# Positional sines by angle addition, loads in order of need, rotation tables moved, and a hint on the loops' closing branch

**Profiler page.** The page is one execution under the profiler, slowest core; times in us unless marked ns, Lnnn a source line. Parts: engine busy times, 40 slices in busy tenths (PEclk is TensorE's granted clock), DMA queues, the critical chain, the costliest instruction groups (busy, mean ns, idle before and its releaser), DMA issues.

```text
span 2667.9 us, 46774 instructions
## 1 busy us (share of the span) xinstructions
PE 2175.1 (82%) x17520; PEld 1235.2 (46%) x17520; DVE 1967.1 (74%) x4192; ACT 1435.0 (54%) x2637; POOL 584.0 (22%) x400
## 2 busy tenths in 40 slices
PE   3799689878779959988779977997877995898777
PEld 3667312354647712246465741225564672223645
DVE  4865789678675589967777469967877657996677
ACT  1234267674733427766653335777473342776755
POOL 0062100124134200040405320004312531003050
PEclk9999779989879969999888987998987996999889
DMA  4000200011000020010100021001100003001010
GB/s 151 0 1 1 72 26 10 15 23 30 15 10 1 2 83 18 10 30 5 31 21 1 1 60 31 18 6 31 24 15 18 1 1 84 18 10 29 7 30 21
DMA packets 58920, 63.92 MB, mean 24 GB/s; under 512 B 17136, under 2 KB 44080, under 8 KB 58160
## 3 DMA queue, kind: packets, MB, share of 16 engines
q1 hardware_dynamic: 55480, 57.77, 8.6%
q10 hardware_dynamic: 3192, 2.90, 0.3%
HBM read 25.19 MB, written 15.01 MB: 15 GB/s over the span
## 4 chain that ended last, share of the span: by engine, by line
PE 47%; DVE 28%; ACT 14%; issue 6%; DMA 2%; SPq 2%; POOL 0%; DVEq 0%; ACTq 0%; POOLq 0%
PE PS L1350 44%; DVE arena L1105 10%; ACT arena L715 7%; DVE arena L1204 2%; ACT arena L658 1%; PE PS L1675 1%; DVE tmp L1179 1%; DVE s_at L1179 1%; DVE arena L1172 1%; PE PS L1368 1%; DMA tmp<-xf 1%; ACT tmp L669 1%; DVE arena L1291 1%; SPq L329 1%; ACT arena L723 1%
## 5 line engine op out<-in xcount | busy, mean ns | idle before, releaser
L1350 PE MATMUL PS<-arena 128*32 128x256 f32 (+4 forms) x10240 | 807.7, 349 | 132.7 <-DVE arena L1105 50.1
L1105 DVE TENSOR_REDUCE arena<-PS 128x1 f32<-128x512 f32 x1024 | 640.5, 685 | 41.1 <-PE PS L1350 41.1
L658 ACT ACTIVATE arena<-PS 128x1024 f32<-128x1024 f32 x512 | 517.9, 1028 | 174.1 <-PE PS L1350 173.0
L1350 PEld LDWEIGHTS PS<-arena 128*32 128x32 f32 (+4 forms) x10240 | 309.2, 121 | 626.0 <-DVE arena L1105 265.6
L610 ACT ACTIVATE arena<-PS 128x512 f32<-128x512 f32 x256 | 150.8, 597 | 244.2 <-PE PS L1350 244.0
L1350 PEld LDWEIGHTS PS<-w2e,arena 128*128 128x128 f32 x2048 | 246.0, 192 | 50.6 <-issue 49.8
L1350 PE MATMUL PS<-w2e,arena 128*128 128x128 f32 x2048 | 247.7, 275 | 0.3
L715 ACT ACTIVATE arena<-PS,arena 128x128 f32<-128x128 f32 x512 | 230.9, 546 | 22.3 <-DVE arena L1241 20.9
L1068 DVE TENSOR_TENSOR arena<-PS,arena 128x512 f32<-128x512 f32 x128 | 86.2, 689 | 208.5 <-PE PS L1350 208.1
L1350 PE MATMUL PS<-wqkv,arena 128*128 128x512 f32 x384 | 179.4, 607 | 25.5 <-ACT arena L697 21.7
L465 POOL TENSOR_TENSOR zz<-zz,arena 128x512 f32<-128x512 f32 x104 | 135.4, 1302 | 265.4 <-DVE arena L1068 236.6
(11 more groups left out here) (301 smaller groups left out, 3435.3 us busy)
## 6 DMA issues: line engine op xcount, KB each, us to landing
arena<-arena SPq DMA_DIRECT2D x120, 128.0 KB, 2.3
scr_q<-arena SPq DMA_DIRECT2D x40, 128.0 KB, 2.5
scr_k<-arena SPq DMA_DIRECT2D x40, 128.0 KB, 2.4
arena<-scr_k SPq DMA_DIRECT2D x24, 200.0 KB
arena<-scr_q SPq DMA_DIRECT2D x24, 192.0 KB
x_in<-in_x SPq DMA_DIRECT2D x5, 512.0 KB, 4.0
out_x<-tmp SPq DMA_DIRECT2D x4, 512.0 KB, 3.9
wqkv<-in_wqkv SPq DMA_DIRECT2D x1, 1536.0 KB, 7.1
```

Of the source, the lines that this page charges most:

```text
L658: act.activation(pb[:, n % 8], pair(2 * (n % 2)), ACT.Exp).then_inc(S["p"], 1)
L1105: dve.tensor_reduce(mxp[:, h % 2, j, t, hf:hf + 1], PS[:, ring_bank("mx", h, n), :], AX, ALU.max)\
L1350: return pe.matmul(o, w, v, start=start, stop=stop, **kw)
```

**Old kernel.**

- median of 3 runs: 2665.46 us (2664.93 to 2665.88)
- the profiled execution's own time: 2669.65 us
- its span in the profile: 2667.9 us
- granted TensorE clock, mean: 0.913 of full speed
- busy: PE, DVE, ACT, POOL: 82%, 74%, 54%, 22%
- chain that ended last, by engine: PE 47%, DVE 28%, ACT 14%, issue 6%, DMA 2%, SP 2%

**Computes.**

```python
# first attention, positions n in [0, 1], for i in (1, 2):
p_i[h, n] = sum over j of c[h, j] * sin(a_i[h, j] * n + b_i[h, j])     # 16 heads x 64 terms, 1024 positions
# second block: pe = sin/cos(pos / denom) ; q, k = q * cos * scale + rotate_half(q) * sin * scale
x = x + attention(layernorm(x)) * silu(ffn(layernorm(x)))              # both blocks
```

**Modification.** Positions are split as n = 128 t + r. Sines and cosines are taken of a*r + b (128 values) and of a*128t (8 values) for each term, side by side in a grid of 136 columns, and the sum over terms is formed by sin(u+v) = sin u cos v + cos u sin v: DVE multiplies the 8-value parts with the coefficients, and PE makes 32 products with 16 columns of output for each pair of heads. ACT makes the angles in sixteen 128-wide operations, and takes each sum's sines for all chunks at once. Loads are put in the order LOAD_P, x, LOAD_A, the rotary source, LOAD_B, LOAD_W, each group with its own semaphore, and engines wait for the group that they need; the waits for the last groups stand inside the loop. Scalars and bf16 casts go from DVE to POOL. The rotary tables come after the first layer-norm and ahead of the copies of the two sums out of PSUM. The loops of all engines get `hint_back_edge=True`.

```diff
 # sync
-            for name, _, _ in RESIDENT: ... .then_inc(S0["w_loaded"], 16)
-            ... nrow, rot_src, band -> k_loaded
+            for name in LOAD_P: ...                       # p_loaded: pos_ab grid rby pos pe_base c_two
+            sp.dma_start(x_in[:], ...)
+            for name in LOAD_A: ...                       # a_loaded: ident k123 norm_w bq
+            ... rot_src, qk_scale                         # r_loaded
+            for name in LOAD_B: ...                       # b_loaded: pick upper ones before vw w_route wo0
+            for name in LOAD_W: ...                       # w_loaded: the rest, band
             sp.wait_ge(S0["one_set"], 1)
             for h in range(H1):
                 sp.dma_start(d["scr_k"][h, STACK:STACK + PIECES_M], one_f...)
-            sp.wait_ge(S0["one_w"], 16 * H1)
-            sp.dma_start(x_in[:], ...)
-            with sp.Fori(0, B) as b:
+            with nc.Fori(0, B, engines=(sp.engine,), hint_back_edge=True) as b:
 # scalar
-            for i in range(2):
-                for c in range(CH):
-                    ...
-                    act.activation(sinb[:, n % 2], u_a[:, n % 2], ACT.Sin, scale=6.283185).then_inc(S0["sn"], 1)
+            for i in range(2):
+                for c in range(CH):
+                    act.activation(turns[:, i, c, 0:P], res["grid"][:, 0:P], ACT.Identity, scale=pa[:, 2 * i, c:c + 1],
+                                   bias=pa[:, 2 * i + 1, c:c + 1]).then_inc(S0["u_ready"], 1)
+            for i in range(2):
+                act.wait_ge(S0["f_ready"], 2 * i + 1)
+                act.activation(sines[:, i], turns[:, i], ACT.Sin, scale=6.283185).then_inc(S0["sn"], 1)
+                act.wait_ge(S0["f_ready"], 2 * i + 2)
+                act.activation(cosines[:, i], near[:, i], ACT.Sin, bias=sc[:, 11:12], scale=6.283185)...
 # vector
-            ... casts; 16 rounds of tensor_scalar, tensor_scalar, tensor_tensor on 1024 columns
+            dve.wait_ge(S0["p_loaded"], 16 * len(LOAD_P))
+            dve.tensor_tensor(turns[:, :, :, P:GRID], ..., ALU.mult).then_inc(S0["alpha_ready"], 1)
             ... positional-encoding angles
+            for i in range(2):
+                dve.wait_ge(S0["u_ready"], CH * (i + 1))
+                link(dve.tensor_scalar(near[:, i], turns[:, i], MAGIC, MAGIC, ALU.add, ALU.subtract))
+                dve.tensor_tensor(turns[:, i], turns[:, i], near[:, i], ALU.subtract).then_inc(S0["f_ready"], 1)
+                dve.wait_ge(S0["f_ready"], 2 * i + 1)
+                dve.scalar_tensor_tensor(near[:, i], turns[:, i], -1.0, turns[:, i], ALU.mult, ALU.min)...
+            parts(0)
-            ... scalars, rotary tables, copies of the two sums; dve.wait_ge(S0["act0"], 3)
             dve.wait_ge(x_loaded, 16)
+            parts(1)
             norm_scales(x_in, 1e-5)
             norm_apply(x_in, xn, xn_tiles)
+            dve.wait_ge(S0["r_loaded"], 32)
+            ... rotary tables
+            dve.wait_ge(S0["p_ps"], 2)
+            ... copies of the two sums
 # tensor
-            pe.wait_ge(S0["w_loaded"], 16 * len(RESIDENT))
-            ... 16 rounds of 8 products, 128x16
+            for i in range(2):
+                o = PS[:, 2 + i, 0:T * H0].rearrange("p (t h) -> p t h", h=H0)
+                for k, (v, w) in enumerate(((cosines, part_s), (sines, part_c))):
+                    pe.wait_ge(S0["sn"], 2 * i + 2)
+                    pe.wait_ge(S0["parts"], 2 * i + k + 1)
+                    for c in range(CH):
+                        ins = mm(o[:, :, 2 * c:2 * c + 2], v[:, i, c, 0:P], w[:, i, c], ...)
+            pe.wait_ge(S0["a_loaded"], 16 * len(LOAD_A))
 # gpsimd, ahead of its loop
+            ... casts of ident, pick, band; twelve scalar operations and gam, formerly on DVE
```

More of the change, by code:

```diff
@@ L48 @@
 KEYS = 2 * WIN
+GRID = P + T
 TWO_PI = 2.0 * np.pi
@@ L128, in take @@
             return v.rearrange(f"p ({names}) -> p {names}", **{f"d{i}": s for i, s in enumerate(shape)})
[L131 to L134, removed]
+        turns = take([2, CH, GRID])
+        near = take([2, CH, GRID])
+        sines = take([2, CH, GRID])
+        cosines = take([2, CH, GRID])
+        part_s = take([2, CH, T, 2])
+        part_c = take([2, CH, T, 2])
         ang = take([T, W // 2])
         ang_k = take([T, W // 2])
-        rot_src = take([T, 4, DL])
         p2s = take([T, H0])
-        band_f = take([2, KEYS])
-        one_f = take([2, N], BF16)
+        rot_src = take([T, 4, DL], at=17920)
+        band_f = take([2, KEYS], at=20096)
+        one_f = take([N], BF16, at=21504)
         used[0] = 0
@@ L248, in build @@
         go, x_loaded, out_done, xn_tiles = sem("go"), sem("x_loaded"), sem("out_done"), sem("xn_tiles")
-        S0 = {n: sem(n) for n in "w_loaded k_loaded one_set one_w dve0 act0 u_ready sn p_ps p_read2".split()}
+        S0 = {n: sem(n) for n in """p_loaded a_loaded b_loaded r_loaded w_loaded one_set one_w casts dve0 act0 pool0 pa_ready
+        u_ready alpha_ready f_ready sn parts ang_ready p_ps p_read2""".split()}
         def stepper(eng, s):
@@ L327, in _ @@
         def _(sp):
-            for name, _, _ in RESIDENT:
+            for name in LOAD_P:
+                sp.dma_start(res[name][:], d[name]).then_inc(S0["p_loaded"], 16)
+            sp.dma_start(x_in[:], d["x"][0].rearrange("(t p) w -> p t w", p=P)).then_inc(x_loaded, 16)
+            for name in LOAD_A:
+                sp.dma_start(res[name][:], d[name]).then_inc(S0["a_loaded"], 16)
+            sp.dma_start(rot_src, d["rot_src"]).then_inc(S0["r_loaded"], 16)
+            sp.dma_start(res["qk_scale"][:], d["qk_scale"]).then_inc(S0["r_loaded"], 16)
+            for name in LOAD_B:
+                sp.dma_start(res[name][:], d[name]).then_inc(S0["b_loaded"], 16)
+            for name in LOAD_W:
                 sp.dma_start(res[name][:], d[name]).then_inc(S0["w_loaded"], 16)
-            sp.dma_start(nrow, d["nrow"]).then_inc(S0["k_loaded"], 16)
-            sp.dma_start(rot_src, d["rot_src"]).then_inc(S0["k_loaded"], 16)
-            sp.dma_start(band_f, d["band"]).then_inc(S0["k_loaded"], 16)
+            sp.dma_start(band_f, d["band"]).then_inc(S0["w_loaded"], 16)
             sp.wait_ge(S0["one_set"], 1)
             for h in range(H1):
-                sp.dma_start(d["scr_k"][h, STACK:STACK + PIECES_M], one_f[0:PIECES_M, 0]).then_inc(S0["one_w"], 16)
-            sp.wait_ge(S0["one_w"], 16 * H1)
+                sp.dma_start(d["scr_k"][h, STACK:STACK + PIECES_M], one_f[0:PIECES_M]).then_inc(S0["one_w"], 16)
             scr_q, scr_k, scr_m = d["scr_q"], d["scr_k"], d["scr_m"]
-            sp.dma_start(x_in[:], d["x"][0].rearrange("(t p) w -> p t w", p=P)).then_inc(x_loaded, 16)
             sp.sem_inc(S["out_gone"], 1)
-            with sp.Fori(0, B) as b:
+            with nc.Fori(0, B, engines=(sp.engine,), hint_back_edge=True) as b:
                 x_next = d["x"][bass.ds(b + 1, 1)].rearrange("a (t p) w -> p (a t) w", p=P)
@@ L353, in _ @@
                     if hf == 0:
+                        sp.wait_ge(S0["one_w"], 16 * H1)
                         sp.wait_ge(S["scr_w0"], 16 * PARTS_W)
@@ L442, in _, with link @@
         def _(pool):
-            with pool.Fori(0, B) as b:
+            c0 = [0]
+            def link(ins):
+                c0[0] += 1
+                ins.then_inc(S0["pool0"], 1)
+                pool.wait_ge(S0["pool0"], c0[0])
+            pool.wait_ge(S0["a_loaded"], 16 * len(LOAD_A))
+            pool.tensor_copy(identb[:], res["ident"][:]).then_inc(S0["casts"], 1)
+            pool.wait_ge(S0["dve0"], 2)
+            rby = res["rby"]
+            link(pool.tensor_scalar(sc[:, 6:7], rby[:, 0:1], 0.1, 1.0, ALU.mult, ALU.add))
+            link(pool.tensor_scalar(sc[:, 7:8], rby[:, 1:2], 0.05, None, ALU.mult))
+            link(pool.tensor_tensor(sc[:, 8:9], sc[:, 6:7], sc[:, 7:8], ALU.add))
+            link(pool.tensor_scalar(sc[:, 12:13], rby[:, 2:3], 0.15, None, ALU.mult))
+            link(pool.tensor_tensor(sc[:, 8:9], sc[:, 8:9], sc[:, 12:13], ALU.add))
+            link(pool.tensor_scalar(cq, sc[:, 8:9], 1.0 / float(np.sqrt(DK)), None, ALU.mult))
+            link(pool.tensor_tensor(bqc, res["bq"][:, 0:1], cq, ALU.mult))
+            link(pool.tensor_scalar(ofac, rby[:, 2:3], EPS_ADAPTIVE, 1.0, ALU.mult, ALU.add))
+            link(pool.tensor_scalar(epsr, rby[:, 1:2], 0.1, 1.0, ALU.mult, ALU.add))
+            link(pool.tensor_scalar(epsr, epsr, 1e-5, None, ALU.mult))
+            link(pool.tensor_scalar(sc[:, 10:11], rby[:, 2:3], 0.05, None, ALU.mult))
+            link(pool.tensor_tensor(sc[:, 10:11], sc[:, 10:11], sc[:, 6:7], ALU.add))
+            pool.wait_ge(S0["b_loaded"], 16 * len(LOAD_B))
+            pool.tensor_copy(pick[:].rearrange("p (h a) -> p h a", a=A0), bc(res["pick"][:], [P, H0, A0], 2))\
+                .then_inc(S0["casts"], 1)
+            pool.wait_ge(S0["w_loaded"], 16 * (len(LOAD_W) + 1))
+            pool.tensor_copy(band[:], band_f).then_inc(S0["casts"], 1)
```

(92 more changed lines are left out.)

**Predicted.** The prediction took the start as one chain before the loop, with DVE's remaining work bounding it afterwards, plus issue at the seams. Sum: 2665.5 - 69 - 5 = about 2591 us, range 2577 to 2604.

**Effect.** Faster: a run takes 2.7% less time than it did.

| | before | after |
|---|---|---|
| median | 2665.67 us (4 runs, 2664.93 to 2666.13) | 2595.53 us (4 runs, 2589.16 to 2598.66) |
| ratio | | 0.9734, 95% interval 0.9715 to 0.9753 |
| profiled execution, its span | 2669.65, 2667.9 us | 2598.66, 2596.8 us |
| granted TensorE clock, mean | 0.913 | 0.908 |
| busy: PE, DVE, ACT, POOL | 82%, 74%, 54%, 22% | 83%, 74%, 55%, 23% |

The account below looks back on a forecast made before the run.

Parts of the forecast that it names:

- 69 us at the start: Before the batch loop: loop's work starts near 37 instead of 109, 72 us gained, less 3 for fetches and hops.
- 5 at the three seams: Loop's closing branch: a third to a half of 4.86 us of issue hidden at each of three seams; 5 us taken.
- the whole start stood in one chain: Until 109.34 us nothing of the loop runs; loads, constant writes and sixteen rounds of sines stand in one chain.
- DVE's list of durations: Start: DVE's remaining work, from six small loads through layer-norm, rotary tables and two copies, was summed to 35 us.
- ACT's first copies: First copies inside the loop: delayed about 2 us by ACT's exponential and a table load, so loop's work starts near 37.
- PE's products: Start: 32 products at 0.374 were to take 12 us beside DVE's work and end earlier.
- 3 us off for fetches and hops: Start: 3 us subtracted from the 72 us gained, for fetches and hops.
- a lower granted clock: PE, 1,254 us of the chain: clock 0.85 in place of 0.913 costs 93 us, giving 2684; chance of slower 0.02.

**Why the prediction was right in the large and wrong in two terms.**

The forecast was 2591 us, from 69 us at the start and 5 at the three seams between turns of the loop. Measured were 2595.5 us. Cut in the profiled executions, the start gave 74.4 us, the seams 1.6, and the four turns' bodies took 5.3 back. So the sum came out near partly by luck: its misses had different signs.

**The main cause is the start, and it is two parts that add.** The batch loop's first sum of scores moved from 115.67 to 41.28 us. With only the wait for all loads put back it came at 69.89 us, 28.6 later, and the kernel took 2619.8 us. With only the old sums put back it came at 82.99 us, 41.7 later, and the kernel took 2624.0. Together that is 70.3 of the 74.4 us; the remaining 4 us were not taken apart by a run. In the trace of the kernel before, the casts and scalars that left DVE for POOL stood in the chain for 1.3 us (34.10 to 35.39) and 2.5 us (92.27 to 94.82), which would account for most of it. The forecast said that the whole start stood in one chain, which these two runs bear out.

**DVE's list of durations held.** The forecast added up DVE's work to 35 us, from loads through layer-norm and the rotary tables to the copies of the sums; DVE ended those copies at 34.57. ACT's first copies were forecast near 37 and began at 36.47. PE's products were taken for 12 us, beside DVE; they took from 18.96 to 32.76. The count behind the 12 us was wrong, since a product is two rows in the records (32 products are 64 rows of 374 ns, which overlap); nothing hung on it, as the rotary tables kept DVE until 33.92.

**The start was still sized 5 us too small.** Two steps did that. The forecast set ACT's copies of after (37) against PE's transposes of before (109), two different events; ACT's copies began at 111.35 before, and like against like the gain is 74.9. And it took 3 us off for fetches and hops, which the trace after doesn't show: the gaps between DVE's operations are 0.02 to 0.03 us, but for one of 0.16 and a wait of 0.66 for ACT, which the forecast had in its list.

**The seam's 5 us was the mis-sized term: it was 1.6.** The forecast took a third to a half of the 4.86 us of issue at the turn's seam as hidden by the hint. The chain named one wait where several ended together. Before, DVE idled 5.58 us and ACT 7.33 at the first seam, both for issue, and ACT, DVE and PE came back at 751.68, 751.93 and 752.10 us. With the hint DVE idled 1.85 us, released by SP's signal, while ACT still waited 3.90 us in its sequencer and its table load came 5.45 us after DVE's last operation, against 5.34 before. The products at the head of the turn need ACT's copies, so the seam went from 12.1 to 11.5 us only. Without the hint at all the seams were 12.0 to 12.2. That it was ACT's place and not its work was shown by ten idle instructions put ahead of ACT's loop: ACT's table load then came 1.65 us after DVE's last operation, the seams fell to 8.0 us, and the kernel took 2577.9 us, 17.6 less than with the change as it stands; 10.6 of that lie at the seams. The place alone, without a hint, was not run; the kernel before comes nearest to it (ACT's loop begins at the same instruction, its branch stands two nearer), and its seams are 12.0 to 12.2. So the hint is worth 4.1 us a seam where it takes hold of every engine, and 0.3 to 0.8 in this change.

On a branch back the Trainium skill, "Runtime: NRT & Kernel Launch", section "Instruction fetch mechanics", says: "A taken branch whose target isn't in the current 2-page window forces a DMA fetch of the target page before execution can continue". No run here shows that this is what holds ACT. The transfers of 675 to 676 us in the kernel after, in the middle of ACT's 3.90 us of issue, do hold three packets of the instruction queues (queue and kind: packets, MB, share of 16 engines):

```profile
q8 instruction: 1, 0.02, 6.6%
q14 instruction: 2, 0.02, 3.9%
```

But the rows don't name the engine, and three such packets came where ACT was back early as well: at 670 to 671 us with the ten idle instructions and at 712 to 713 with the old sums put back, each over a microsecond after ACT's return (668.89 and 711.07). So what ACT waits for in its 3.90 us stays open. Why a place ten instructions further on, or two nearer, makes the hint work was not settled either; one place where it fails and two where it works are known (with ACT's branch at instruction 833, and at 831 and 843).

**The bodies' 5.3 us had no term.** The forecast had named a lower granted clock, as the way to a slower kernel, for a loss of 93 us; a lower clock goes with these 5. Three turns' bodies of 630.2 to 630.8 us stand against one of 623.3 in the same execution. In one of the three the clock stayed at 1.2 GHz for most of a 10 us stretch (granted 0.58) in which it was mostly at 2.4 GHz in the turn of 623.3 (0.93). That the change makes such turns is not shown: the kernel before had one of 630.7 us with the same stretch at 0.56, and with all loads awaited again all four took 626.8 to 627.7; and the execution profiled was the slowest of the kernel's four. The kernel's runs also spread over 9.5 us, where those of before beside them spread over 1.2; on other chips before spread over 6 and 12 us. What sets the moment at which the clock rises was not tried.

The rotary tables ahead of the sums' copies keep that gain rather than add to it: with that order alone undone DVE stood 5.45 us for PE's sums, and the first sum of scores came 4.7 us later; in the kernel before, DVE did not wait for the sums at these copies.

**What to carry to other kernels.**

- Before a wait for all loads at the start is taken as given, ask which few loads the first operation needs: here six small ones were there at 4.9 us, and all of them with sixteen small writes at 35, and the difference was worth 28.6 us; an expensive table that is a sine of a sum of two indices can be made from two small ones.
- When a wait at a seam is to be hidden, look at every engine's return and not at the one that the chain names: the chain shows the last, and others may end within half a microsecond of it. A hint on a branch is judged engine by engine in the trace after it, and if one engine still waits for issue, moving its loop by a few instructions is a cheap trial (here 10.6 us over three seams).
- Where runs of one kernel spread by more than the part in question is worth, cut the trace at the same operation in each turn and compare the pieces: parts of 0.5 to 4.7 us were read so in runs that spread over 9.5.

**What the runs showed of the hardware that was not expected.**

- A hint for the closing branch worked on ACT with the branch at instruction 831 and 843 of its program and not at 833: 1.6 against 5.2 to 5.7 us from DVE's last operation to ACT's return, at all three seams of each of these executions.
- The old rounds took 41 us of PE for 192 rows whether the loads were awaited or not (41.13 and 41.12 us): they ran at PE's pace, with ACT waiting 33.1 us for it in both.
- Twelve scalar operations on 128x1 tiles took POOL 9.4 us (from 9.92 to 19.35, up to 1.27 us each) where DVE had taken about 0.17 us for most; off the path of the start it cost nothing.
- Sixteen ACT operations of 128x128 with scale and bias from a tile took 6.26 us together, overlapping, 479 ns each in the mean. The Trainium skill, "ScalarE: Activation LUTs", section "What ACT_TABLE_LOAD costs", gives 186 ns and 0.833 ns a column, and about 93 ns more for each such operand. For this shape that is 479 ns, an estimate from that page, and the trace agrees. Its 1283 ns for a table load is what the trace shows as well (1.28 us at each).
